# Expert slots from prefix sums on TensorE, V copied out last, first scores ahead of the last expert product

## What was changed

The counts of earlier slots, their sum over the token tiles and the total per expert are accumulated by 32 bfloat16 matmuls in PSUM, on a one-hot buffer with 16 tiles of zeros in front, instead of two float32 matmuls and a prefix addition on VectorE; VectorE reads the sums from PSUM. Both picks of a token go through one multiplication, one sum and one conversion, and GpSimd waits for these alone. ScalarE copies the four parts of V out after all parts of Q and K. PE makes the scores of the first attention unit ahead of the last expert product, and ScalarE waits with the second unit's exponentials for that product.

```diff
@@ -244,8 +244,8 @@
         ident = sb("ident", [P, P])
         identb = sb("identb", [P, P], BF16)
         behind = sb("behind", [P, P], BF16)
-        before = sb("before", [P, P])
-        ones = sb("ones", [P, P])
+        before = sb("before", [P, P], BF16)
+        ones = sb("ones", [P, P], BF16)
         causal = sb("causal", [P, CW])
         zeros = sb("zeros", [P, D])
         minus_one = sb("minus_one", [MPART, CW], BF16)
@@ -552,9 +552,10 @@
                 if k:
                     two_parts(2 * k)
                     two_parts(2 * k + 1)
-                values_out(k)
                 if k == 2:
                     route.act(act)
+            for k in range(NC):
+                values_out(k)
 
             act.wait_ge(m_mm, 4)
             act.dma_start(W1[:, :].rearrange("p (e f) -> p e f", e=E), w1T.rearrange("e p f -> p e f")).then_inc(ew_in, 16)
@@ -580,6 +581,8 @@
                 if n == len(ALL_UNITS) - 1:
                     evacuate(g, NC - 1, 0, CW // 2, psM[:, 1, :])
                 heads = 1 if side_by_side(c, j) else 2
+                if n == 0 + 1:
+                    act.wait_ge(ffn.y_mm, MT)
                 for p in range(2):
                     act.wait_ge(s_mm, 2 * n + p + 1)
                     if p == 0 and n >= 2:
@@ -821,10 +824,12 @@
                             fin.spread(pe, k, psM, o_row)
                         for k in PROJECT_AT.get(q, ()):
                             fin.project(pe, k, psM, psS)
-                    scores(g, q, 0)
+                    if (g, q) != (0, 0):
+                        scores(g, q, 0)
                     for n in range(cuts[0], cuts[1]):
                         max_item(n)
-                    scores(g, q, 1)
+                    if (g, q) != (0, 0):
+                        scores(g, q, 1)
                     for n in range(cuts[1], cuts[2]):
                         max_item(n)
                     if q:
@@ -850,6 +855,10 @@
                 max_item(n)
             pe.wait_ge(ew_in, 16 * (2 + E))
             for t in range(ffn.EARLY, ffn.STEPS):
+                if t == ffn.STEPS - 1:
+                    pe.wait_ge(ffn.h_ok, MT)
+                    scores(0, 0, 0)
+                    scores(0, 0, 1)
                 ffn.pe(pe, t, ident, psS, psM, psO, max_item)
             ffn.pe_end(pe)
             for g in range(NG):
@@ -869,23 +878,26 @@
     def __init__(self, nc, sb, sem, tcmp):
         self.nc = nc
         t = lambda name, dt=F32: sb("rt_" + name, [P, NT, E], dt)
-        self.L, self.L2, self.oh1, self.oh2, self.oh = t("L"), t("L2"), t("oh1"), t("oh2"), t("oh")
+        self.L, self.L2 = t("L"), t("L2")
+        self.oh_behind = sb("rt_oh", [P, 2 * NT, E], BF16)
+        self.oh = self.oh_behind[:, NT:, :]
+        both = sb("rt_both", [P, 2, NT, E])
+        self.both, self.oh1, self.oh2 = both, both[:, 0, :, :], both[:, 1, :, :]
+        self.of_both = sb("rt_of_both", [P, 2, NT, E])
         self.key, self.absl, self.d1, self.d2 = t("key"), t("absl"), t("d1"), t("d2")
         self.fac, self.keep, self.e1, self.e2 = t("fac"), t("keep"), t("e1"), t("e2")
         self.desc = sb("rt_desc", [P, E])
         self.m1, self.m2, self.k1, self.k2 = (sb(f"rt_{n}", [P, NT]) for n in ("m1", "m2", "k1", "k2"))
         self.s1, self.s2, self.w1, self.w2 = (sb(f"rt_{n}", [P, NT]) for n in ("s1", "s2", "w1", "w2"))
-        self.cum = [sb(f"rt_cum{b}", [P, 8 + NT, E]) for b in range(2)]
-        self.pre = t("pre")
-        self.tot = t("tot")
         self.slot = t("slot")
         self.over = sb("rt_over", [P, E, NT])
         self.steps = sb("rt_steps", [P, NT])
         self.tiles = [sb(f"rt_tiles{b}", [P, 4 + E]) for b in range(2)]
         self.ntile = sb("rt_ntile", [P, E])
         self.base = sb("rt_base", [P, E])
-        self.sf = [sb(f"rt_sf{b}", [P, NT]) for b in range(2)]
-        self.si = [sb(f"rt_si{b}", [P, NT], I32) for b in range(2)]
+        self.sf = sb("rt_sf", [P, 2, NT])
+        self.si_both = sb("rt_si", [P, 2, NT], I32)
+        self.si = [self.si_both[:, b, :] for b in range(2)]
         self.tau = sb("rt_tau", [P, MT])
         self.tcmp = tcmp
         self.texp = sb("rt_texp", [P, MT])
@@ -903,6 +915,7 @@
 
     def pool_constants(self, pool):
         nc = self.nc
+        nc.gpsimd.memset(self.oh_behind[:, 0:NT, :], 0.0).then_inc(self.cst, 1)
         nc.gpsimd.iota(self.desc[:, :], [[-1, E]], base=E, channel_multiplier=0,
                        allow_small_or_imprecise_dtypes=True).then_inc(self.cst, 1)
         nc.gpsimd.iota(self.steps[:, :], [[P, NT]], base=0, channel_multiplier=0,
@@ -921,8 +934,16 @@
         nc = self.nc
         pe.wait_ge(self.oh_ok, 1)
         ohf = self.oh[:, :, :].rearrange("p i e -> p (i e)")
-        nc.tensor.matmul(psO[:, 128:256], before[:, :], ohf, start=True, stop=True)
-        nc.tensor.matmul(psO[:, 256:384], ones[:, :], ohf, start=True, stop=True).then_inc(self.pre_ps, 1)
+        n = NT * E
+        pe.wait_ge(self.cst, 4)
+        nc.tensor.matmul(psO[:, n:2 * n], before[:, :], ohf, start=True, stop=False)
+        for k in range(1, NT):
+            nc.tensor.matmul(psO[:, n:2 * n].rearrange("p (i e) -> p i e", e=E), ones[:, :],
+                             self.oh_behind[:, NT - k:2 * NT - k, :], start=False, stop=(k == NT - 1))
+        for i in range(NT):
+            last = nc.tensor.matmul(psO[:, 2 * n:2 * n + E], ones[:, :], ohf[:, i * E:(i + 1) * E], start=(i == 0),
+                                    stop=(i == NT - 1))
+        last.then_inc(self.pre_ps, 1)
 
     @staticmethod
     def over_e(t):
@@ -934,8 +955,8 @@
         v, A, over_e = self.nc.vector, whole, self.over_e
         desc = self.desc[:, :].unsqueeze(1).to_broadcast([P, NT, E])
         dve.wait_ge(lg_ps, 1)
-        dve.wait_ge(self.cst, 3)
-        for t in (*self.cum, *self.tiles):
+        dve.wait_ge(self.cst, 4)
+        for t in self.tiles:
             v.memset(t[:, :, :] if len(t.shape) == 3 else t[:, :], 0.0)
         link(v.tensor_copy(A(self.L), psO[:, 0:NT * E].rearrange("p (i e) -> p i e", e=E)))
         link(v.tensor_reduce(out=self.m1[:, :], in_=A(self.L), axis=AX.X, op=ALU.max))
@@ -992,16 +1013,8 @@
 
         v, A = self.nc.vector, whole
         dve.wait_ge(self.pre_ps, 1)
-        link(v.tensor_copy(A(self.pre), psO[:, 128:256].rearrange("p (i e) -> p i e", e=E)))
-        link(v.tensor_copy(A(self.tot), psO[:, 256:384].rearrange("p (i e) -> p i e", e=E)))
-        link(v.tensor_copy(self.cum[0][:, 8:, :], A(self.tot)))
-        b = 0
-        for k in (1, 2, 4, 8):
-            link(v.tensor_tensor(self.cum[1 - b][:, 8:, :], self.cum[b][:, 8:, :], self.cum[b][:, 8 - k:8 + NT - k, :],
-                                 ALU.add))
-            b = 1 - b
-        cum = self.cum[b]
-        count = cum[:, 8 + NT - 1, :]
+        prefix = psO[:, NT * E:2 * NT * E].rearrange("p (i e) -> p i e", e=E)
+        count = psO[:, 2 * NT * E:2 * NT * E + E]
 
         link(v.tensor_tensor(self.over[:, :, :], count.unsqueeze(2).to_broadcast([P, E, NT]),
                              self.steps[:, :].unsqueeze(1).to_broadcast([P, E, NT]), ALU.is_gt))
@@ -1014,14 +1027,12 @@
         upto = self.tiles[t][:, 4:]
         link(v.tensor_tensor(self.base[:, :], upto, self.ntile[:, :], ALU.subtract))
 
-        link(v.tensor_tensor(A(self.slot), cum[:, 8:, :], A(self.tot), ALU.subtract))
-        link(v.tensor_tensor(A(self.slot), A(self.slot), A(self.pre), ALU.add))
         link(v.scalar_tensor_tensor(out=A(self.slot), in0=self.base[:, :].unsqueeze(1).to_broadcast([P, NT, E]),
-                                    scalar=float(P), in1=A(self.slot), op0=ALU.mult, op1=ALU.add))
-        for b, oh in enumerate((self.oh1, self.oh2)):
-            link(v.tensor_tensor(A(self.L2), A(self.slot), A(oh), ALU.mult))
-            link(v.tensor_reduce(out=self.sf[b][:, :], in_=A(self.L2), axis=AX.X, op=ALU.add))
-            v.tensor_copy(self.si[b][:, :], self.sf[b][:, :]).then_inc(self.slots_ok, 1)
+                                    scalar=float(P), in1=prefix, op0=ALU.mult, op1=ALU.add))
+        link(v.tensor_tensor(self.of_both[:, :, :, :], self.slot[:, :, :].unsqueeze(1).to_broadcast([P, 2, NT, E]),
+                             self.both[:, :, :, :], ALU.mult))
+        link(v.tensor_reduce(out=self.sf[:, :, :], in_=self.of_both[:, :, :, :], axis=AX.X, op=ALU.add))
+        v.tensor_copy(self.si_both[:, :, :], self.sf[:, :, :]).then_inc(self.slots_ok, 2)
 
         dve.wait_ge(p3_ok, 2 * NC)
         link(v.tensor_tensor(self.tcmp[:, :, :], self.tau[:, :].unsqueeze(2).to_broadcast([P, MT, E - 1]),
@@ -1031,7 +1042,7 @@
         v.tensor_scalar(self.tile_cols[:, :], self.texp[:, :], float(F), None, ALU.mult).then_inc(self.slots_ok, 1)
 
     def pool_slots(self, pool):
-        pool.wait_ge(self.slots_ok, 3)
+        pool.wait_ge(self.slots_ok, 2)
         pool.wait_ge(self.filled, 16)
 
     def scatter(self, pool, xn, slot_x, n):
```

## The program it belongs to

```python
# x: (1, 2048, 128); 16 heads of 8; 8 experts, 128 -> 512 -> 128
xn = layernorm(x)
Q, K, V = einsum('bsm,qhkm->qbhsk', xn, w_qkv)          # 16 heads, d_k = 8
attn = softmax(causal(Q K^T / sqrt(8))) V
s = concat_heads(attn) @ w_o.T

logits = xn @ gate_w.T                                   # (2048, 8)
weights, selected = phi_routing(logits)                  # top 2 of 8 per token
ffn = sum over e: wte[:, e] * ((silu(xn @ w1[e].T) * (xn @ w3[e].T)) @ w2[e].T)
out = x + s * silu(ffn)
```

## Where the time went without the edit

| | us |
|---|---|
| Median of 3 runs (lowest, highest) | 644.38 (642.75, 644.55) |
| The profiled execution's own time | 643.18 |
| Its span in the trace | 641.3 |
| PE busy | 596.4 (93%) |
| VectorE busy | 474.6 (74%) |
| ScalarE busy | 354.1 (55%) |
| GpSimd busy | 142.5 (22%) |

### Its profile

How to read it: one execution, slowest core, us unless ns; L and a number is a source line. 1 busy time by engine, 2 the same in 40 slices (tenths; PEclk the granted TensorE clock), 3 DMA queues, 4 the chain that set the end, 5 groups by cost and what they waited for, 6 DMA issues and landing times.

```text
span 641.3 us, 10671 instructions
## 1 busy us (share of the span) xinstructions
PE 596.4 (93%) x3763; PEld 275.4 (43%) x3763; DVE 474.6 (74%) x1194; ACT 354.1 (55%) x471; POOL 142.5 (22%) x213
## 2 busy tenths in 40 slices
PE   3839968999999989999999999999999999989996
PEld 2602125788888753333243333333333233322443
DVE  7589957667665417888887888878788878865673
ACT  2510152433444457767766666667666766765762
POOL 5447797000000001161443020510000000210110
PEclk9955557999999999999999999999999999997998
DMA  8469610111111132211122101011000002002010
GB/s 245 149 199 311 193 42 13 39 43 38 42 42 38 38 101 92 63 44 58 49 93 61 40 1 45 30 45 46 17 5 17 3 0 75 1 7 52 7 44 17
DMA packets 38333, 39.22 MB, mean 61 GB/s; under 512 B 4314, under 2 KB 31130, under 8 KB 38090
## 3 DMA queue, kind: packets, MB, share of 16 engines
q1 hardware_dynamic: 29498, 27.78, 14.0%
q10 hardware_dynamic: 6736, 6.56, 3.4%
q0 software_dynamic: 2048, 4.20, 2.3%
HBM read 23.58 MB, written 14.84 MB: 60 GB/s over the span
## 4 chain that ended last, share of the span: by engine, by line
PE 79%; DVE 10%; POOL 4%; issue 3%; ACT 2%; DMA 1%; DVEq 0%; SPq 0%
PE psO L810 19%; PE psM L753 18%; PE psS L781 17%; PE psO L1199 6%; POOL slot_x L1040 4%; PE psS L1154 4%; PE psS L1156 3%; PE psS L1155 3%; PE psM L1186 3%; DVE junk L668 2%; PE psS L762 2%; DVE rest L1372 2%; DVE mpart L665 1%; DVE W L1388 1%; PE psO L1176 1%
## 5 line engine op out<-in xcount | busy, mean ns | idle before, releaser
L587 ACT ACTIVATE probs<-psS 128x1024 f32<-128x1024 f32 (+1 forms) x288 | 265.7, 974 | 124.2 <-PE psS L781 78.1
L665 DVE TENSOR_REDUCE mpart<-psM 128x1 f32<-128x512 f32 x384 | 243.9, 685 | 33.6 <-PE psM L753 31.4
L753 PE MATMUL psM<-K,Q 72*128 72x512 bf16 (+3 forms) x640 | 211.9, 378 | 17.7 <-DVE mpart L668 8.0
L781 PE MATMUL psS<-Q,K 75*128 75x512 bf16 (+3 forms) x640 | 169.9, 351 | 2.3 <-ACT probs L587 1.3
L810 PE MATMUL psO<-probs,VA 128*16 128x512 f32 (+3 forms) x1280 | 140.9, 521 | 0.3 <-ACT probs L587 0.3
L668 DVE CUSTOM_DVE_ANT_0 junk<-psM,causal 128x128 bf16<-128x128 f32 (+3 forms) x256 | 112.4, 487 | 32.4 <-PE psM L753 31.8
L753 PEld LDWEIGHTS psM<-K,Q 72*128 72x128 bf16 x640 | 55.3, 98 | 169.8 <-DVE mpart L665 80.6
L781 PEld LDWEIGHTS psS<-Q,K 75*128 75x128 bf16 x640 | 60.0, 99 | 62.4 <-ACT probs L587 14.6
L476 POOL CAST msplit<-mfull 128x16 bf16<-128x16 f32 x16 | 3.2, 198 | 260.1 <-DVE mfull L674 260.1
L1240 ACT ACTIVATE probs<-psS 128x512 f32<-128x512 f32 x39 | 23.4, 599 | 63.0 <-PE psS L1156 63.0
L810 PEld LDWEIGHTS psO<-probs,VA 128*16 128x16 f32 x1280 | 24.0, 95 | 52.2 <-issue 46.3
(11 more groups left out here) (162 smaller groups left out, 535.8 us busy)
## 6 DMA issues: line engine op xcount, KB each, us to landing
K<-kparts SPq DMA_DIRECT2D x16, 288.0 KB
Q<-qparts SPq DMA_DIRECT2D x16, 288.0 KB
attn_raw<-xnT SPq DMA_DIRECT2D x12, 256.0 KB, 2.4
slot_x<-zeros SPq DMA_DIRECT2D x1, 2496.0 KB, 11.4
ff_xg<-slot_x SPq DMA_DIRECT2D x39, 64.0 KB, 1.9
slot_y<-ff_y SPq DMA_DIRECT2D x39, 64.0 KB, 1.5
W<-w1T ACTq DMA_DIRECT2D x1, 2048.0 KB, 17.6
W<-w3T ACTq DMA_DIRECT2D x1, 2048.0 KB, 12.4
```

What stands on the lines that cost most here:

```text
L587: nc.scalar.activation(probs[:, q % 2, 2 * p:2 * p + heads, :], psS[:, 2 * p:2 * p + heads, :], ACT.Exp, scale=SCALE).then_inc(s_exp, 1)
L665: nc.vector.tensor_reduce(out=mpart[:, h, i, c:c + 1], in_=bank, axis=AX.X, op=ALU.max).then_inc(m_red, 1)
L753: nc.tensor.matmul(bank[:, 0:w], Q[b][0:SK, i // TC, h, i % TC * P:(i % TC + 1) * P], K[b][0:SK, c, h, 0:w], start=True, stop=True).then_i ...
L781: last = nc.tensor.matmul(bank[:, at + off:at + off + w], K[b][0:SKM, k // TC, h, k % TC * P:(k % TC + 1) * P], Q[b][0:SKM, c, h, first:CW ...
```

## A guess before measuring

Up to 89 us one line of VectorE arithmetic, maxima and GpSimd scatters bounds it; attention is PE-bound. 3.1 + 0.6 + 0.5 + 0.5 + 0.35 - 1.1, about 4.0, plus 1.0 at the hand-over: 644.4 becomes 639.4 us, range 637.0 to 642.2.

## Timing with the edit

Change in run time: -1.1%.

The changed kernel takes 634.96 us (median of 4 runs, 632.46 to 638.01) against 643.57 (median of 4 runs, 642.54 to 644.55): ratio 0.9893, 95% interval 0.9854 to 0.9932, so 8.6 us less, where 5.0 had been forecast. The profiled execution took 632.46 us, its span is 630.7 us, 10.6 less than before.

A forecast was written before the change was run, and what follows sets the result against it.

The forecast's parts named there:

- attention is PE-bound and keeps it: In attention, after the hand-over: bound by PE, it keeps the whole forecast gain of 5.0 us.
- one more slice of the experts at half speed: In the experts: earlier start puts one more 16 us slice at half clock, costing 8 us, ending at 647.4; slower 0.04.
- VectorE's chain: Before the first expert tile: VectorE's start on the causal maxima, 42.58, alone counts; it moves about 4.0 us sooner.
- The slot arithmetic: VectorE, 34.22 to 37.32: two PSUM copies and four prefix additions all go, gaining 3.1 us.
- The blocking: VectorE's small tile-count additions before the maxima: meeting a GpSimd subtraction again costs 1.1 us.
- V's copy: ScalarE's V copy of 0.58 us, between parts VectorE waits for: moving it last gains 0.5 us.
- scatters and experts move up whole: From scatters through gathers to experts: all move up by the full early gain of about 4.0 us.
- The hand-over: Experts to attention: scores fill ScalarE's 2.23 us wait, but the last y ends later; second unit gains about 1.0 us.

## Afterwards

### Why the prediction missed its range though the moved work gained what was forecast

**The main cause.** Between the two profiled runs the span fell by 10.6 us, in three parts. The instructions that moved give 5.3 us, read at the last turn of the row maxima, where PE transposes what GpSimd has cut (572.82 to 567.50). The rest is TensorE's clock: in the kernel before, PE waits 1.60 us at that turn, and about two microseconds later the granted clock falls from 2.4 to 1.2 GHz and stays there for some ten; it cost 4.4 us in the pair of profiles (gain of 9.71 us at the third output projection on PE, 5.32 at the turn). A second fall, over PE's last work (0.50 between 636 and 639 us), goes with the remaining 0.9. The changed kernel's profile has the same wait and neither fall. With six matmuls that nobody reads put into that wait and nothing else touched, the kernel before went from 642.77 to 638.65 us; with the same six in the changed kernel, that one took 634.01. So with the wait filled in both, the change is worth 4.6 us, close to the 5.0 that were forecast (the filled runs of the changed kernel still spread from 632.08 to 636.40); the other 4 us of the 8.6 between the medians go with the clock.

**Where the forecast failed.** The step that failed is the last one, in which attention keeps the 5.0 us unchanged ("attention is PE-bound and keeps it"): the clock in attention was put at nothing, and counted only as a way to lose time at the experts. What the runs showed in its place is that the profiled pair gained 4.4 us more behind the last turn. The clock row of the kernel before showed a 7 at its 37th slice; a stretch of half speed behind a wait was in the 644 us and could go as well as come. The forecast was 639.4 us with a range of 637.0 to 642.2; less the 4.4 us of that stretch it is 635.0, next to the median of 634.96. That match is luck in part, as nothing in the change is aimed at that wait, and the median mixes runs of several heights: 632.46 and 633.50 at mean clocks of 0.944 and 0.942, 636.42 and 638.01 at 0.937 and 0.936. The loss that the forecast feared, one more slice of the experts at half speed, didn't occur: the clock rose during the first expert tiles, between 103 and 104 us before and between 99 and 100 after, so it moved with the work.

**VectorE's chain, right.** Forecast was that VectorE's start on the first causal maxima decides when the scatters and experts begin, and that it moves by 4.0 us; it moved by 4.21, and the last scatter by 4.28. The slot arithmetic by itself, from the last subtraction for the parts of Q and K to the first maximum, went from 8.97 us (33.61 to 42.58) to 5.78 (32.59 to 38.37), 3.2 less against 3.1 forecast. The blocking did come back: three additions that took 0.57 us undisturbed took 1.56 while GpSimd subtracted. The Trainium skill says in its page GPSIMD Engine Reference, section Specifications, that GpSimd shares its SBUF interfaces with VectorE and contends with instructions that have two SBUF inputs; the trace agrees, by 1.0 us.

**V's copy, mis-sized and then absorbed.** Copying V out last was put at 0.5 us; VectorE's waits for ScalarE ahead of its subtractions shrank by 0.48 (2.64 to 2.16) and 0.34 (1.20 to 0.86), so 0.8. The kernel with the slot arithmetic alone says the same: its first maximum came 1.08 us later, 0.31 of which it was late from the start. But the next step, that scatters and experts move up whole, failed: the first expert product moved by 3.35 us while its transposition moved by 4.34, because ScalarE splits the weights first, and in both traces it begins at 78.03 us, when the last of them have landed. With the slot arithmetic alone, and V as before, the transposition ran 1.09 us later than in the changed kernel, and yet the first product stood at 87.33 against 87.19. By the end of the experts the gain had grown again from 3.35 to 3.83 us; the clock's rise, which came 3.9 us sooner, fits that, but no run separates it.

**The hand-over, under-sized.** Moving the first attention scores ahead of the last expert product was put at 1.0 us. Measured on the second unit's scores, it was 1.4: they started 5.24 us sooner, 3.83 of which had been gained by the end of the experts (the copy of the last y but two, 228.99 to 225.16). The forecast had charged the last y with all of the scores' time, but PE had been idle for 0.57 us ahead of that y, waiting for the copy of the one before, and the scores filled this too. With the scores moved alone the last turn came 0.98 us sooner in a run whose experts had ended 0.46 later, 1.4 us again.

**What stays open.** It is not known why the same wait of 1.6 us brings the fall in one kernel and not in another. With the slot arithmetic alone the fall was there (one run, 639.75 us, turn at 569.52); with the scores alone it was not (turn at 571.84, six runs at mean clocks of 0.940 or more, 637.09 us). So neither the length of the wait nor more time saved decides. The Trainium skill says in TensorE: Matmul & The Clock Gate, section What's actually happening, that the gate's rhythm runs free of the kernel and the same kernel can differ from run to run; that agrees with 20 of 26 runs of the kernel before at mean clocks of 0.932 or less and six at 0.937 or more, but doesn't show which instant matters. That the changed kernel's two slower runs (636.42 and 638.01 us, clocks 0.937 and 0.936) had a fall is likely by their clocks, and was not seen in a trace of them. The one profile at 0.937, of the changed kernel with V copied between the parts, had a shorter one (0.62 on average from 570.90 to 575.40 us), so theirs need not have been the full ten microseconds.

### What to carry to other kernels

Read the clock row to its end before summing: a slice below full speed behind a short PE wait is time that a shift elsewhere can remove, as it did here, and it belongs in the range on both sides. Filling the wait with matmuls that nobody reads is a cheap test of it, worth 4.1 us here; filled in both kernels, it also shows what the change is worth by itself. When a chain is shortened, look for the next thing on the receiving side that arrives at a fixed time, such as weights.

### What the runs showed of the hardware

A wait of about 1.60 us on PE was followed by some ten microseconds at half clock in the profiles of the kernel before and of the kernel with the slot arithmetic alone, and by none in three profiles with the same wait; by their mean clocks, 20 of 26 runs of the kernel before had it. The start of the kernel varied too: in three of the six experiments' profiles the clock stood at 0.57 on average between 22 and 30 us, where it was 1.00 in the profiles before and after the change. VectorE then waited 2.40 us in place of 1.18 for PE's routing product, and its first maximum came about 2 us later (40.34 against 38.37). 32 small matmuls on a one-hot buffer took 1.5 us on PE (28.45 to 29.91), about 0.05 us each, and ended 3.3 us before VectorE needed them.
